# Selective scan block on 8 cores: B and C as broadcast rows, dt*x in PSUM, two of sixteen states with their roles swapped

## Chip, cores and metric

One Trainium2 chip, 8 cores, each with 2 of the 16 images and no exchange between cores. The metric is the device time of the slowest core in microseconds (us). Engines: PE (TensorE), DVE (VectorE), ACT (ScalarE), POOL (GpSimd), SP (SyncE, which only starts DMAs).

## What is computed

A VMamba-like block on x of 16 x 128 x 64 x 64 (float32): a 1x1 convolution to 256 channels, a depthwise 3x3, SiLU, a projection to `xi` and `z` (SiLU on `xi`), a selective scan over the 4096 tokens in both directions, layer norm, a gate with SiLU(z), a projection, a second layer norm, a 1x1 convolution back to 128 channels, and the shortcut. The part that matters here, for each direction k and channel c, with 16 states n:

```python
x_dbl = einsum('bkcl,kdc->bkdl', xs, x_proj_w)        # 16 ranks of dt, 16 rows of B, 16 rows of C
dt = softplus(einsum('bkrl,kcr->bkcl', dt, dt_proj_w) + dt_proj_b)
dA = exp(dt_t[..., None] * A[None])
hs = hs * dA + (dt_t * x_t)[..., None] * B_t[:, :, None, :]
y_t = einsum('bkcn,bkn->bkc', hs, C_t)
```

## The kernel before

The program is written engine by engine, with semaphores; no scheduler moves anything. A core walks 32 steps: 2 images x 2 directions (k) x 8 windows (w) of 512 tokens. The 256 channels are two halves (a = 0, 1) of 128 partitions, so one row of work is 128x512 for one half. Every step has 16 slots, one per state n, and each engine has its own function `step` with a loop over n. All 16 states of a step need the same four things:

- decay = exp(dt * A_n): ACT, `decays` (L968), two instructions of 128x512 into a ring of four slots in SBUF, called two slots ahead of the state that uses them; it waits until the scan four states back is done;
- u = (dt*x) * B_n: DVE, `make_u` (L1236), two instructions into the two PSUM banks `u_bank`; one operand is `dtx` in SBUF, the other `b_bank` in PSUM, in which PE has spread row n of B over 128 partitions (`spread_b`, L576);
- h = scan(decay, u): DVE, `scan` (L1240), two instructions, half 1 first, into a ring of four slots; it waits until POOL has used the slot (h four states back);
- h * C_n: POOL, `hc` (L1346), one instruction of 128x1024; the C rows come from DRAM by broadcast DMAs of two rows each (`load_c`, L942, issued by ACT) and PE adds the products up, turned, in `y_bank` (`add_y`, L513).

In the same slots the next step's dt is prepared: PE `low_ranks` (L545) makes the 112 rows that hold B three times, C and the ranks of dt; ACT and PE split B into three bfloat16 parts (`split_high`, `split_mid`, `split_low` with `subtract`, slots 1 to 3); `dt_proj` and `dt_linear` stand in slots 4 and 5, `dt_softplus` in slot 6; POOL adds (`dt_sum`, L1323, slots 9 and 10) and multiplies with x (`dt_times_x`, L1330, slots 11 and 12) into one of two buffers `dtx`.

Beside that, steps differ in what else they carry. Convolution and projection of later windows: the first 6 steps (image 0, first direction, w = 0 to 5) carry two such units, an "early" and a "late" one, the others at most the late one. The early one has ACT load another function table, apply SiLU to `hidden` in slot 5 and load the table back (L1091, L898, L1093), and again around `xi` and `z` in slot 7 (L1095, L890, L1097). The two layer norms run one and two windows behind, once both directions of a window are there. DVE takes statistics (`norm_stats`, L1207, `norm_moments`), then adds epsilon (`norm_var`, L1220), POOL raises to the power -0.5 (`inverse_root`, L1308), and DVE makes the shift from moments and rstd, both in SBUF (`norm_shift`, L1227); ACT normalizes. Norm 1 has its root after `hc` of slot 5 and its shift in slot 7, between the products and the scans of state 7; norm 2 has its root after `hc` of slot 7 and its shift in slot 9, at the same place. 13 steps carry both norms, 2 norm 1 alone, 1 norm 2 alone; 10 steps carry neither a norm nor an early unit; 6 are the early ones.

What sets the order: every engine follows its own list, and the waits above join them. DVE has the scans and nothing may pass them.

## Time and profile before

| | us |
|---|---|
| median of the runs (2 runs, 2043.9 to 2044.03) | 2043.97 |
| the profiled execution, its own time | 2023.29 |
| its span, slowest core (core 3) | 2021.5 |
| spans of all cores | 2015.2 to 2021.5 |

The profiled execution is 20.7 us (1.0%) below the median of the timed runs, so differences are worked out against its own time and then taken off the median. In a row of the timeline "x2" merges two instructions in a row of the same kind: its start is that of the first, its length runs to the end of the second. Instructions on DVE overlap a little, so the distance from one start to the next is a better price than the mean.

### The profile page before, as it was taken

How to read it: one execution, taken by the hardware profiler on the slowest of the kernel's cores; microseconds unless marked ns; L12 is line 12 of the kernel's file. 1: busy time of each engine (PE TensorE's matmuls, PEld its weight loads, DVE VectorE, ACT ScalarE, POOL GpSimd, SP SyncE). 2: the span in 40 equal slices, each digit the busy share in tenths (PEclk: the TensorE clock that was granted, in tenths of full speed). 3: DMA queues.
4: the chain of work that ended last, by engine and by line, in shares of the span. 5: the costliest groups of instructions: out<-in, count | busy, mean ns of one | idle time of the engine just before them, and what ended most of it. 6: DMA issues, size and time to landing. Idle time of an engine off the chain costs nothing.

```text
span 2021.5 us, 24172 instructions; the slowest of 8 cores (2015.2 to 2021.5 us)
## 1 busy us (share of the span) xinstructions
PE 1663.7 (82%) x7588; PEld 1120.6 (55%) x7588; DVE 1888.3 (93%) x2415; ACT 1291.7 (64%) x2151; POOL 1429.8 (71%) x708
## 2 busy tenths in 40 slices
PE   5799999888888888888888888887777677787775
PEld 5567776665565655565556555554444454454443
DVE  1099999999999999999999999999999999999992
ACT  2477777776667687777777666665455566665653
POOL 0076677777777777777778777777777777778763
PEclk9988899998788999999999877866566687877777
DMA  3333334433333232333333333322223232332220
GB/s 90 101 105 112 94 111 114 116 117 101 98 108 98 94 122 98 106 112 104 122 122 112 96 100 102 98 97 87 81 87 100 76 103 85 106 108 85 91 83 32
DMA packets 116836, 200.92 MB, mean 99 GB/s; under 512 B 47750, under 2 KB 66256, under 8 KB 116708
## 3 DMA queue, kind: packets, MB, share of 16 engines
q10 hardware_dynamic: 37888, 135.28, 21.0%
q1 hardware_dynamic: 78820, 64.10, 11.3%
q8 instruction: 60, 0.98, 0.2%
q14 instruction: 68, 0.56, 0.1%
HBM read 177.32 MB, written 22.02 MB: 99 GB/s over the span
## 4 chain that ended last, share of the span: by engine, by line
DVE 41%; issue 29%; PE 21%; ACT 4%; DMA 2%; POOL 1%; DVEq 1%; SPq 1%; ACTq 0%; POOLq 0%
DVE h L1240 22%; DVE u_bank L1236 16%; PE y_bank L513 5%; PE pre_bank L545 3%; PE post_bank L523 3%; PE pre_bank L567 2%; PE b_bank L576 2%; PE u_bank L523 2%; ACT decay L968 2%; PE post_bank L628 2%; DVE stats L1207 1%; DVE shift L1227 1%; DVEq L171 1%; POOL hc L1346 1%; PE y_bank L606 1%
## 5 line engine op out<-in xcount | busy, mean ns | idle before, releaser
L1346 POOL TENSOR_TENSOR hc<-h,c_rows 128x1024 f32<-128x1024 f32 x512 | 1208.0, 2359 | 465.0 <-DVE h L1240 463.8
L1240 DVE TENSOR_TENSOR_SCAN h<-decay,carry,u_bank 128x512 f32<-128x512 f32 x896 | 1093.2, 1259 | 0.2 <-issue 0.2
L968 ACT ACTIVATE decay<-dt,A 128x512 f32<-128x512 f32 x1024 | 681.9, 717 | 245.5 <-DVE h L1240 242.3
L1236 DVE TENSOR_TENSOR u_bank<-dtx,b_bank 128x512 f32<-128x512 f32 x1024 | 647.2, 675 | 63.4 <-POOL dtx L1330 59.1
L513 PE MATMUL y_bank<-ident,hc 128*128 128x128 f32 x4096 | 677.5, 319 | 8.2 <-POOL hc L1346 6.7
L513 PEld LDWEIGHTS y_bank<-ident,hc 128*128 128x128 f32 x4096 | 541.0, 163 | 178.3 <-issue 149.0
L576 PE MATMUL b_bank<-parts,select 48*128 48x512 bf16 x512 | 228.0, 446 | 299.9 <-DVE u_bank L1236 297.2
L576 PEld LDWEIGHTS b_bank<-parts,select 48*128 48x128 bf16 x512 | 48.5, 95 | 490.4 <-DVE u_bank L1236 382.0
L1240 DVE TENSOR_TENSOR_SCAN h<-decay,u_bank 128x512 f32<-128x512 f32 x128 | 148.4, 1199 | 0.0
L1323 POOL TENSOR_TENSOR dt<-dt_exp,dt_lin 128x512 f32<-128x512 f32 x64 | 81.2, 1270 | 93.6 <-ACT dt_exp L959 93.6
L523 PE MATMUL pre_bank<-x_halo,conv_w 128*128 128x256 f32 x540 | 139.5, 401 | 0.0
L523 PEld LDWEIGHTS pre_bank<-x_halo,conv_w 128*128 128x128 f32 x540 | 104.1, 203 | 13.1
L523 PE MATMUL post_bank<-x_halo,conv_w 128*128 128x256 f32 x432 | 111.3, 407 | 0.0
L950 ACT ACTIVATE dt_exp<-pre_bank,dt_b 128x512 f32<-128x512 f32 x64 | 44.2, 691 | 92.2 <-PE pre_bank L567 92.2
L545 PE MATMUL pre_bank<-xi,low_w 128*112 128x512 f32 x128 | 95.2, 886 | 0.9 <-DMA dt_b<-in_dt_b 0.9
L523 PEld LDWEIGHTS post_bank<-x_halo,conv_w 128*128 128x128 f32 x432 | 84.9, 206 | 12.3 <-issue 1.2
L567 PE MATMUL pre_bank<-low_rows,dt_w 16*128 16x512 f32 x128 | 91.1, 798 | 0.0
L1330 POOL TENSOR_TENSOR dtx<-dt,xi 128x512 f32<-128x512 f32 x64 | 81.4, 1272 | 0.0
L1022 ACT ACTIVATE o<-o,shift,rstd 128x256 f32<-128x256 f32 x64 | 33.3, 592 | 65.7 <-DVE shift L1227 65.7
L628 PE MATMUL post_bank<-out_w,gated 128*128 128x256 f32 x232 | 65.2, 405 | 0.0
L536 PE MATMUL pre_bank<-hidden,in_w 128*128 128x256 f32 x216 | 62.8, 444 | 0.0
L915 ACT COPY low_rows<-pre_bank 48x512 f32<-48x512 f32 x32 | 18.6, 582 | 68.2 <-PE pre_bank L545 67.7
(126 smaller groups left out, 1454.1 us busy)
## 6 DMA issues: line engine op xcount, KB each, us to landing
c_rows<-c_scratch ACTq DMA_DIRECT2D x256, 512.0 KB, 3.8
xi<-xi_scratch SPq DMA_DIRECT2D x32, 512.0 KB, 4.6
xi_scratch<-xi_out SPq DMA_DIRECT2D x32, 256.0 KB, 2.9
z_scratch<-z_out SPq DMA_DIRECT2D x32, 256.0 KB, 2.9
z_in<-z_scratch SPq DMA_DIRECT2D x16, 512.0 KB, 6.5
x_in<-in_x SPq DMA_DIRECT2D x16, 256.0 KB, 6.8
out<-result SPq DMA_DIRECT2D x16, 256.0 KB, 2.1
x_halo<-in_x SPq DMA_DIRECT2D x28, 128.0 KB, 5.8
```

The source lines that it names most:

```text
L513: return mm(out, in_, ident[:, :], is_transpose=True, start=start, stop=True, skip_group_check=True)
L523: last = mm(out, conv_w[:, tap, a * P:(a + 1) * P], x_halo[par][:, dy:dy + ROWS, dx:dx + W], start=(tap == 0), stop=False)
L545: last = mm(pre_bank[0:LOW, :], low_w[:, c, :], xi[par][:, c, :], start=(c == 0), stop=(c == HALVES - 1))
L567: mm(pre_bank[:, :], dt_w[DT_AT:LOW, a * P:(a + 1) * P], low_rows[DT_AT:LOW, :], start=True, stop=True).then_inc(s_dtp, 1)
L576: mm(b_bank[n % 2][:, :], select[:, n, :], parts[par][:, :], start=True, stop=True).then_inc(s_b, 1)
L628: mm(out, gated[:, c, j * P:(j + 1) * P], out_w[:, c, :], start=(c == 0), stop=False)
L968: last = run(decay[:, n % RING, a, :], dt[s % 2][:, a, :], ACT.Exp, scale=A[:, s // WINS % DIRS, a, n:n + 1])
L1236: V.tensor_tensor(u_bank[a][:, :], dtx[par][:, a, :], b_bank[n % 2][:, :], ALU.mult).then_inc(done, 1)
L1240: V.tensor_tensor_scan(h[:, n % RING, a, way], decay[:, n % RING, a, way], u_bank[a][:, way], 0.0 if st.fresh else carry[:, n, a:a + 1], A ...
L1323: G.tensor_tensor(dt[par][:, a, :], dt_exp[:, a, :], dt_lin[:, a, :], ALU.add).then_inc(s_dt, 1)
L1330: G.tensor_tensor(dtx[par][:, a, :], dt[par][:, a, :], xi[par][:, a, :], ALU.mult).then_inc(s_dtx, 1)
L1346: G.tensor_tensor(hc[:, n % RING, :, :], h[:, n % RING, :, :], c_rows[:, n % C_RING, :].rearrange("p (a n) -> p a n", a=1).broadcast_to((P ...
```

## The change

1. B comes to SBUF as C did: `low_w` has 48 rows (ranks, B, C); ACT copies the 48 rows (`copy_low`, slot 1), stores 32 of them to DRAM, and each `load_bc` brings two rows of B and two of C to all 128 partitions (1 MB for the former 512 KB), issued one pair earlier (m = n // 2 + 2). The split, `subtract`, `spread_b`, `select` and `minus` are gone. `dt_proj` and `dt_linear` move to slots 3 and 4, `dt_softplus` to 5.
2. `dtx` is one buffer, and ACT copies it into two PSUM banks (`fill_dtx`, slot 15, once the last products of the step are done; they are the banks that `b_bank` had). DVE's products read dt*x there and B in SBUF.
3. For states 6 and 10 (`SWAPPED`) DVE makes no product. POOL makes u for both halves (`make_u`, 128x1024) into the ring slot of `decay` in SBUF, right after `hc` of slots 3 and 7, and ahead of the root of norm 2 in slot 7. ACT makes the decays of these states in `u_bank` (`swapped_decays`), in the slot before theirs, each half once the scan of the state before has freed its bank. The scan takes its two operands from the other places.

```diff
-LOW = DT_AT + RANK
+LOW = RANK + 2 * STATES
+SWAPPED = (6, 10)
...
-                if n in (2, 3):
-                    subtract(s1, n - 2)
-                if n in (4, 5):
-                    dt_proj(s1, n - 4)
+                if n in (3, 4):
+                    dt_proj(s1, n - 3)
...
+            def load_bc(s1, par, m):
+                act.wait_ge(s_bcst, 16 * (s1 + 1))
+                wait(act, s_hc, s1 * STATES + 2 * m + 2 - C_RING)
+                at = 2 * (m % C_PAIRS)
+                src = bc_dram[par:par + 1, :, 2 * m:2 * m + 2, :].broadcast_to((P, 2, 2, WIN))
+                nc.scalar.dma_start(bc_rows[:, :, at:at + 2, :], src).then_inc(s_bc[m % C_PAIRS], 16)
+
+            def fill_dtx(s1, a):
+                act.wait_ge(s_dtx, HALVES * s1 + a + 1)
+                wait(act, (s_u0, s_u1)[a], plain_before(s1 * STATES))
+                nc.scalar.copy(dtx_bank[a][:, :], dtx[:, a, :]).then_inc(s_fill, 1)
...
+            def swapped_decays(s, n):
+                for a, freed in ((1, s_h1), (0, s_h)):
+                    act.wait_ge(freed, s * STATES + n)
+                    run(u_bank[a][:, :], dt[s % 2][:, a, :], ACT.Exp,
+                        scale=A[:, s // WINS % DIRS, a, n:n + 1]).then_inc(s_sdecay, 1)
...
                     if n + 2 < STATES:
-                        decays(s, n + 2)
+                        if n + 2 not in SWAPPED:
+                            decays(s, n + 2)
+                        if n + 1 in SWAPPED:
+                            swapped_decays(s, n + 1)
...
-                    V.tensor_tensor(u_bank[a][:, :], dtx[par][:, a, :], b_bank[n % 2][:, :], ALU.mult).then_inc(done, 1)
+                    V.tensor_tensor(u_bank[a][:, :], dtx_bank[a][:, :], bc_rows[:, 0, n % C_RING, :], ALU.mult).then_inc(done, 1)
...
+                    rows = decay[:, n % RING, a, way], u_bank[a][:, way]
+                    if n in SWAPPED:
+                        rows = rows[::-1]
+                    V.tensor_tensor_scan(h[:, n % RING, a, way], rows[0], rows[1],
...
+            def make_u(st, n):
+                pool.wait_ge(s_bc[n // 2 % C_PAIRS], 16 * (2 * st.s + n // C_RING + 1))
+                G.tensor_tensor(decay[:, n % RING, :, :], dtx[:, :, :],
+                                bc_rows[:, 0, n % C_RING, :].rearrange("p (a n) -> p a n", a=1).broadcast_to((P, HALVES, WIN)),
+                                ALU.mult).then_inc(s_su, 1)
...
                                     ALU.mult).then_inc(s_hc, 1)
+                    if n + 3 in SWAPPED:
+                        make_u(st, n + 3)
                     if st.post1 and n == 5:
                         inverse_root(0, st.p1)
                     if st.post2 and n == 7:
                         inverse_root(1, st.p2)
```

POOL, slots 1 to 9 of a step that carries both norms (it begins behind a `gated` row of slot 1; `hc` is the product with C). Before:

```order
L1316 TENSOR_TENSOR gated<-gated,z_in 128x2x256
L1346 TENSOR_TENSOR hc<-h,c_rows 128x1024 x4
L1308 TENSOR_TENSOR rstd<-var_eps,minus_half 128x4
L1346 TENSOR_TENSOR hc<-h,c_rows 128x1024 x2
L1308 TENSOR_TENSOR rstd<-var_eps,minus_half 128x4
L1346 TENSOR_TENSOR hc<-h,c_rows 128x1024 x2
L1323 TENSOR_TENSOR dt<-dt_exp,dt_lin 128x512
```

The same engine and slots now, `decay<-dtx,bc_rows` being the new product for states 6 and 10:

```order
L1299 TENSOR_TENSOR gated<-gated,z_in 128x2x256
L1337 TENSOR_TENSOR hc<-h,bc_rows 128x1024 x2
L1318 TENSOR_TENSOR decay<-dtx,bc_rows 128x1024
L1337 TENSOR_TENSOR hc<-h,bc_rows 128x1024 x2
L1291 TENSOR_TENSOR rstd<-var_eps,minus_half 128x4
L1337 TENSOR_TENSOR hc<-h,bc_rows 128x1024 x2
L1318 TENSOR_TENSOR decay<-dtx,bc_rows 128x1024
L1291 TENSOR_TENSOR rstd<-var_eps,minus_half 128x4
L1337 TENSOR_TENSOR hc<-h,bc_rows 128x1024 x2
L1306 TENSOR_TENSOR dt<-dt_exp,dt_lin 128x512
```

The second product stands between `hc` of slot 7 and the root of norm 2.

ACT, slots 4 to 7 of an early step (`hidden` is the SiLU of slot 5; the two `dt_exp<-dt_exp` rows are the softplus). Before:

```order
L968 ACTIVATE decay<-dt,A 128x512 x2
L982 COPY carry<-h 128x4
L1091 ACT_TABLE_LOAD
L898 ACTIVATE hidden<-post_bank 128x512
L1093 ACT_TABLE_LOAD
L950 ACTIVATE dt_exp<-pre_bank,dt_b 128x512
L951 ACTIVATE dt_lin<-pre_bank,dt_b 128x512
L968 ACTIVATE decay<-dt,A 128x512 x2
L942 DMA c_rows<-c_scratch 128x1024
L957 ACTIVATE dt_exp<-dt_exp 128x1024
L959 ACTIVATE dt_exp<-dt_exp 128x1024
L968 ACTIVATE decay<-dt,A 128x512 x2
```

Now, from the same slot on; `u_bank<-dt,A` are the decays of state 6 in PSUM:

```order
L927 ACTIVATE decay<-dt,A 128x512 x2
L947 ACTIVATE u_bank<-dt,A 128x512 x2
L941 COPY carry<-h 128x4
L1060 ACT_TABLE_LOAD
L864 ACTIVATE hidden<-post_bank 128x512
L1062 ACT_TABLE_LOAD
L916 ACTIVATE dt_exp<-dt_exp 128x1024
L918 ACTIVATE dt_exp<-dt_exp 128x1024
L927 ACTIVATE decay<-dt,A 128x512 x2
L895 DMA bc_rows<-bc_scratch 128x2x1024
L927 ACTIVATE decay<-dt,A 128x512 x2
L941 COPY carry<-h 128x4
```

The decays of state 6, which wait for the scans of state 5, now stand ahead of the SiLU, the softplus and the decays of state 8.

## Rows read from the trace of the kernel before

**Rows 1.** The page's busy times by engine, the slowest core.

```profile
PE 1663.7 (82%) x7588; PEld 1120.6 (55%) x7588; DVE 1888.3 (93%) x2415; ACT 1291.7 (64%) x2151; POOL 1429.8 (71%) x708
```

**Rows 2.** Busy time by stretch: length, PE, PEld, DVE, ACT, POOL, clock, DMA share, GB/s.

```profile
480.00:1983.00 1503.00, 1214.88 (x5521) 799.45 (x5521) 1497.94 (x1939) 963.99 (x1623) 1139.30 (x565) 0.81 0.31 99
```

**Rows 3.** The waits of DVE's products: us in total, times, longest.

```profile
DVE u_bank L1236 <- POOL dtx L1330: 59.1, 1, 59.1
...
DVE u_bank L1236 <- PE b_bank L576: 4.3, 4, 1.4
```

**Rows 4.** Groups by line: shapes, count, busy us, mean ns, idle before them.

```profile
L1346 POOL TENSOR_TENSOR hc<-h,c_rows 128x1024 f32<-128x1024 f32 x512 | 1208.0, 2359 | 465.0 <-DVE h L1240 463.8 <-PE y_bank L513 1.2
L1240 DVE TENSOR_TENSOR_SCAN h<-decay,carry,u_bank 128x512 f32<-128x512 f32 x896 | 1093.2, 1259 | 0.2 <-issue 0.2
L968 ACT ACTIVATE decay<-dt,A 128x512 f32<-128x512 f32 x1024 | 681.9, 717 | 245.5 <-DVE h L1240 242.3 <-POOL dt L1323 2.7
L1236 DVE TENSOR_TENSOR u_bank<-dtx,b_bank 128x512 f32<-128x512 f32 x1024 | 647.2, 675 | 63.4 <-POOL dtx L1330 59.1 <-PE b_bank L576 4.3
...
L1007 ACT COPY o<-post_bank 128x512 f32<-128x512 f32 x29 | 17.0, 587 | 44.9 <-PE post_bank L629 43.8
```

**Rows 5.** DVE's timeline in a plain stretch: start us, us, instruction.

```profile
900.77 1.26 DVE L1236 TENSOR_TENSOR u_bank<-dtx,b_bank 128x512 f32<-128x512 f32 x2
901.95 2.44 DVE L1240 TENSOR_TENSOR_SCAN h<-decay,carry,u_bank 128x512 f32<-128x512 f32 x2
904.31 1.26 DVE L1236 TENSOR_TENSOR u_bank<-dtx,b_bank 128x512 f32<-128x512 f32 x2
```

**Rows 6.** DVE's timeline, slots 7 to 9 of a step with both norms.

```profile
942.52 1.41 DVE L1207 BATCH_NORM_STATS2 stats<-o 128x6 f32<-128x256 f32 x4
...
944.26 0.13 DVE L1227 SCALAR_TENSOR_TENSOR shift<-moments,rstd 128x4 f32<-128x4 f32 x1
...
946.72 1.29 DVE L1236 TENSOR_TENSOR u_bank<-dtx,b_bank 128x512 f32<-128x512 f32 x2
...
951.46 1.36 DVE L1227 SCALAR_TENSOR_TENSOR shift<-moments,rstd 128x4 f32<-128x4 f32 x1
952.74 2.44 DVE L1240 TENSOR_TENSOR_SCAN h<-decay,carry,u_bank 128x512 f32<-128x512 f32 x2
```

**Rows 7.** POOL's timeline in the same slots.

```profile
941.51 2.37 POOL L1346 TENSOR_TENSOR hc<-h,c_rows 128x1024 f32<-128x1024 f32 x1 [0.26 <-DVE h L1240]
946.83 2.36 POOL L1346 TENSOR_TENSOR hc<-h,c_rows 128x1024 f32<-128x1024 f32 x1 [2.95 <-DVE h L1240]
949.15 1.00 POOL L1308 TENSOR_TENSOR rstd<-var_eps,minus_half 128x4 f32<-128x4 f32 x1
950.45 2.35 POOL L1346 TENSOR_TENSOR hc<-h,c_rows 128x1024 f32<-128x1024 f32 x1 [0.29 <-DVE h L1240]
```

**Rows 8.** ACT's timeline, slots 5 to 7 of an early step.

```profile
233.00 1.33 ACT L968 ACTIVATE decay<-dt,A 128x512 f32<-128x512 f32 x2
234.22 0.19 ACT L982 COPY carry<-h 128x4 f32<-128x4 f32 x1
234.43 1.28 ACT L1091 ACT_TABLE_LOAD   x1
235.72 0.60 ACT L898 ACTIVATE hidden<-post_bank 128x512 f32<-128x512 f32 x1
...
240.02 1.05 ACT L957 ACTIVATE dt_exp<-dt_exp 128x1024 f32<-128x1024 f32 x1
...
244.79 0.84 ACT L890 ACTIVATE xi_out<-post_bank,in_b 128x256 f32<-128x256 f32 x2
```

**Rows 9.** DVE's timeline around slots 5 and 6 of that early step.

```profile
231.77 2.45 DVE L1240 TENSOR_TENSOR_SCAN h<-decay,carry,u_bank 128x512 f32<-128x512 f32 x2
```

**Rows 10.** The DMA view: ACT's queue (packets, MB, share), and the loads of C.

```profile
q10 hardware_dynamic: 37888, 135.28, 21.0%
...
c_rows<-c_scratch ACTq DMA_DIRECT2D x256, 512.0 KB, 3.8
```

More of the change, by code:

```diff
@@ L160, in carries_for, with swapped_before, plain_before @@
     return carries_before(s) + (n // 2 + 1 if s % WINS < WINS - 1 else 0)
+def swapped_before(count):
+    s, n = divmod(count, STATES)
+    return s * len(SWAPPED) + sum(m < n for m in SWAPPED)
+def plain_before(count):
+    return count - swapped_before(count)
 def blocks_of(window):
@@ L227, in build @@
         dt = [sb(f"dt{i}", [P, HALVES, WIN]) for i in range(2)]
-        dtx = [sb(f"dtx{i}", [P, HALVES, WIN]) for i in range(2)]
-        parts = [sb(f"parts{i}", [SPREAD, WIN], BF16) for i in range(2)]
-        part_high = sb("part_high", [SPREAD, WIN], BF16)
-        part_mid = sb("part_mid", [SPREAD, WIN], BF16)
+        dtx = sb("dtx", [P, HALVES, WIN])
         low_rows = sb("low_rows", [LOW, WIN])
@@ L265, in build @@
             "p (k n) -> p k n", k=KINDS)
-        fc2_b_in = c_rows[:, 0, 0:1]
-        b_bank = [ps(f"b_bank{i}", [P, WIN]) for i in range(2)]
+        fc2_b_in = bc_rows[:, 0, 0, 0:1]
+        dtx_bank = [ps(f"dtx_bank{a}", [P, WIN]) for a in range(HALVES)]
         u_bank = [ps(f"u_bank{a}", [P, WIN]) for a in range(HALVES)]
@@ L296, in build @@
         s_out_st = sem("output_stored")
-        s_b = sem("b_broadcast")
-        s_cst = sem("c_stored")
-        s_c = [sem(f"c_pair{i}_loaded") for i in range(C_PAIRS)]
+        s_bcst = sem("b_and_c_stored")
+        s_bc = [sem(f"b_and_c_pair{i}_loaded") for i in range(C_PAIRS)]
         s_decay = sem("decay_ready")
+        s_sdecay = sem("decay_in_psum_ready")
+        s_su = sem("u_in_sbuf_ready")
         s_u1 = sem("u1_ready")
@@ L326, in build @@
         s_dtx = sem("dtx_ready")
+        s_fill = sem("dtx_in_psum")
         s_conv = sem("conv_ready")
@@ L714, in _ @@
             pe.wait_ge(s_za, AHEAD)
-            spread_b(0, 0, 0)
             def project(st, n):
@@ L735, in step @@
                 for n in range(STATES):
-                    if n + 1 < STATES:
-                        spread_b(s, n + 1, par)
-                    elif not st.last:
-                        spread_b(s + 1, 0, nxt)
-                    after_sums = st.early is None and n in (2, 3, 4, 5)
+                    after_sums = st.early is None and n in (3, 4)
                     if not after_sums:
@@ L1063, in _ @@
             dt_softplus(0)
+            for a in (1, 0):
+                fill_dtx(0, a)
             decays(0, 0)
@@ L1155, in _ @@
             for a in range(HALVES):
-                affine1(end - 1, a, b_bank[a])
+                affine1(end - 1, a, dtx_bank[a])
             for p in (end - 2, end - 1):
@@ L1246, in step @@
                     if n == 0:
-                        dve.wait_ge(s_dtx, HALVES * (s + 1))
-                    dve.wait_ge(s_b, count + 1)
-                    wait(dve, s_h1, count)
-                    make_u(n, 1, s_u1)
-                    wait(dve, s_h, count)
-                    make_u(n, 0, s_u0)
+                        dve.wait_ge(s_fill, HALVES * s + 1)
+                    if n % 2 == 0:
+                        dve.wait_ge(s_bc[n // 2 % C_PAIRS], 16 * (2 * s + n // C_RING + 1))
+                    if n not in SWAPPED:
+                        wait(dve, s_h1, count)
+                        make_u(n, 1, s_u1)
+                        wait(dve, s_h, count)
+                        if n == 0:
+                            dve.wait_ge(s_fill, HALVES * (s + 1))
+                        make_u(n, 0, s_u0)
                     if st.post2:
@@ L1266, in step @@
                             norm_shift(0, st.p1)
-                    dve.wait_ge(s_u1, count + 1)
-                    dve.wait_ge(s_decay, count + 1)
+                    plain = plain_before(count + 1)
+                    if n in SWAPPED:
+                        done = swapped_before(count)
+                        dve.wait_ge(s_su, done + 1)
+                        dve.wait_ge(s_sdecay, HALVES * done + 1)
+                    else:
+                        dve.wait_ge(s_u1, plain)
+                        dve.wait_ge(s_decay, plain)
                     wait(dve, s_hc, count - RING + 1)
@@ L1273, in step @@
                     scan(n, 1, s_h1)
-                    dve.wait_ge(s_u0, count + 1)
+                    if n in SWAPPED:
+                        dve.wait_ge(s_sdecay, HALVES * (done + 1))
+                    else:
+                        dve.wait_ge(s_u0, plain)
                     scan(n, 0, s_h)
@@ L1394, in edge_table @@
     return in_parts(kinds)
-def select_table():
-    table = np.zeros((SPREAD, STATES, P), np.float32)
-    for r in range(SPREAD):
-        table[r, r % STATES, :] = 1
-    return table.reshape(SPREAD, STATES * P)
-def minus_table():
-    table = np.zeros((SPREAD, 2, LOW), np.float32)
-    for i in range(2):
-        for r in range((i + 1) * STATES, SPREAD):
-            table[r, i, r] = -1
-    return table.reshape(SPREAD, 2 * LOW)
 def kernel(**inputs):
```

122 lines of the change are left out of this document (37 added, 85 removed).

## Prediction

> **What bounds the kernel now.** I read the busy times first, then the stretches, then the waits of DVE, and last the timelines of DVE and POOL side by side. DVE is busy 93% of the span, POOL 71%, ACT 64% [rows 1], and between 480 and 1983 us DVE is busy 1497.9 of 1503 us [rows 2]. From its first product on it waits for next to nothing: 59.1 us once, before that product, and 4.3 us in four waits for B, all of them in the early steps [rows 3]. So the time is DVE's list, end to end, and a microsecond taken from the list counts in full as long as no other engine's result comes late. Two of its scans take 2.36 us from start to start and two products 1.18, 3.54 for a state [rows 5]. POOL and ACT wait for DVE 463.8 and 242.3 us [rows 4]: that is their slack as a sum. The question is where it stands, since the change ties both closer to DVE.
>
> **What is taken away.** DVE loses the two products of states 6 and 10 in each of 32 steps: 64 pairs x 1.18 = 75.5 us. PE loses `spread_b` and the two `subtract`, ACT three casts; neither is waited for outside the early steps, so this is worth only the 4.3 us. Gross: 79.8 us.
>
> **What is added, operation by operation.** DVE's remaining products swap their kinds of operand (dt*x from PSUM, B from SBUF). Before they too read one from each; I take the same 675 ns. The trace has no such row; the ends are 587 (ACT's copy of this shape) and 1259 (the scan, one operand from each) [rows 4]. The swapped scan reads its decay from PSUM and u from SBUF: again one of each, 1259 by the same row; the ends are the same. ACT's exponential into PSUM: between 587 and 717, taken as 0.64 us apart in a pair. POOL's product for both halves has the shape of `hc`, 2.36 us; 64 of them add 151 us to 1429.8, 1581 of some 2000, not the bound. ACT's `fill_dtx`, 2 x 0.6 us, starts when the products of state 15 are done and has the two scans (2.36) above it: hidden, as long as ACT has come to slot 15. At the very start nothing hides it; the decays of state 0 stand behind it, 0.5 to 1.5 us once, taken as 0.5 because PE's and ACT's work ahead of it gets shorter.
>
> A load of B and C is 1 MB. ACT's queue used 21.0% of 2021.5 us for 135.28 MB [rows 10], 3.1 us per MB on all 16 engines; a load of 512 KB lands after 3.8 us, 1.6 of it transfer, so I estimate 2.2 + 3.3 = 5.5 us, with 3.8 and 7.6 as ends. The tightest is the pair of states 10 and 11: it is issued in slot 6, about 2 to 2.7 us after the scans of state 5 (behind the first softplus instruction), and POOL asks for it after `hc` of state 7, 8.4 us after them at the earliest. It is there in time.
>
> **GpSimd and the shift.** This is the largest loss. DVE's `norm_shift` is a 128x4 instruction. At 944.26 it takes 0.13 us: POOL's last product had ended at 943.88. At 951.46 it takes 1.36 us and ends at 952.82: POOL's product, started at 950.45, ends at 952.80 [rows 6, 7]. In every step with norm 2 the pattern is the same, 14 times. So this instruction, which reads moments and rstd from SBUF, stands still while POOL's product runs, and the scan behind it starts 6.0 us after the products of state 8 (952.74 - 946.72).
>
> Now put zero at the end of the scans of state 5, in a step with both norms. POOL: `hc` 0.16 to 2.5, root of norm 1 to 3.5, then `hc` of state 6 at once, since DVE has left out two products and is done with state 6 at 2.4: 3.5 to 5.9. DVE: scans to 2.4, products of 7 to 3.6, statistics 1.74 (942.52 to 944.26) to 5.3; the shift then finds POOL busy until 5.9, where before it found it idle. Loss 0.5 us. The scans of 7 end at 8.2. POOL: `hc` 8.4 to 10.7, the new product to 13.1, the root to 14.1, `hc` of state 8 from 14.1 to 16.5 without a gap. DVE would come to the shift of norm 2 at 13.0. It waits for the root until 14.1, and then for POOL's product until 16.5; the scans of 9 start 8.2 us after the products of 8 and not 6.0. Loss 2.15 us. Of the 2.36 gained nothing is left in these steps.
>
> The Trainium skill has the rule ("SBUF — State Buffer", "Who interferes with whom"): a DVE instruction with two SBUF inputs and a GpSimd instruction that reads SBUF exclude each other for the whole instruction, whoever is first. The two shifts agree with it. By the same rule the DVE instructions with at most one SBUF input (the `memset`, the statistics, and all products and scans of the changed kernel) do not wait; if the `memset` of slot 5 did, the sum would be some 1.1 us worse in 15 steps, 16 us.
>
> Sum over the 32 steps: at slot 9, 14 x 2.15 = 30.1; at slot 7, 13 x 0.5 = 6.5, and in the two steps with norm 1 alone 2 x 0.95, since the shift comes right behind the products there and POOL has just begun: 8.4 in all.
>
> **ACT in the early steps.** `swapped_decays` waits for the scans of state 5, and ACT, which was ahead, has to do everything behind it after that. The scans of state 5 start at 231.77 and end at 234.13 [rows 9]; ACT's decays of state 7 run to 234.33 [rows 8], so the first half of the decays of state 6 is ready at 234.95 and DVE stands 0.8 us. From its second half to the first half for state 10 ACT has: carry 0.19, table 1.28, SiLU 0.60, table 1.28, softplus 2.1, decays of 8 and 9 2.55, carry 0.19, table 1.28, xi and z 1.6, table 1.28, decays of 11 1.23, 0.64: 14.2 us. Counted from DVE's start on state 6 that is 0.65 + 14.2 = 14.9; DVE comes to state 10 at 2.36 + 3 x 3.54 = 13.0. It stands 1.9 us more. Loss 2.7 us in each of 6 early steps: 16.2. In the other steps there are no table loads at this place and the decays of 8 are done some 5 us after the scans of 5, against 7.1.
>
> At the end of a step with both norms the normalization of norm 2 follows the decays of state 10 now and is some 3 us later against the scans of 9; ACT's last affine and `fill_dtx` then end at about 19.4 us after the scans of 9, and DVE is through state 15 at 20.1. That fits, with 0.7 us to spare.
>
> **The sum.** 79.8 - 30.1 - 8.4 - 16.2 - 0.5 = 24.6 us. Profiled execution 2023.3 - 24.6 = 1998.7; median 2043.97 - 24.6 = 2019.4, called 2020. Most of this comes from the 10 plain steps.
>
> **Rivals.**
> *The port is free when the root is done.* If DVE's shift gets in between the root and `hc` of state 8, the scans of 9 start at 14.3 and slot 9 costs nothing: 30.1 us more, 1990. For it: DVE's instruction is queued and ready. Against: after its roots and products POOL starts the next a few hundredths before the last has ended (946.83 + 2.36 = 949.19, next at 949.15) [rows 7], and its input is long there.
> *Nothing of all this comes late.* 79.8 - 0.5: 1965. For it: the slack as a sum. Against: the timelines above.
> *The products or scans cost more in their new form.* 896 products, 128 swapped scans; each 0.03 us on a product costs 27 us and takes the gain away: 2045. For it: no row of that form. Against: one operand from each memory before and after.
> *The loads come late, slower than before.* The place is POOL's product for state 10, which holds back `hc` and the swapped scan. A load issued 2.0 to 2.7 us after state 5 that lands after L us stalls DVE from about L = 8.4 on (2.4 for the product, against 13.0), by L - 8.4 in each of 26 steps, and more in the early ones. From L = 11 it is 68 us, 2088. For it: the eight cores read 1 MB each at the same time, twice as much as now, and the DMA share rises from 0.31 to over 0.5. Against: today's 3.8 us. It decides from three times today's.
> *It does not do what it says* would be that DVE's list is no shorter; the order of the instructions rules that out.
>
> **How the numbers follow.** Forecast 0.50; port free 0.16; nothing late 0.09; dearer forms 0.14; loads late 0.11. A run within 2% of before (2003 to 2085, about what a measurement of this kernel can tell from no change) has the forecast but for 0.04, most of the dearer forms and half of the loads. Faster by over 2%: port free and nothing late, 0.25 less 0.01 for their edge, and 0.04: 0.28. Slower by over 2%: half of the loads and 0.01 of the forms, 0.06. Same: 0.66. The range reaches down to the free port and up past the dearer forms by a little: 1987 to 2048.
>
> **What would show it.** In the changed trace: the shift of norm 2 some 2.4 us or more including the wait for rstd, ending with POOL's `hc` of state 8, in 14 steps; the shift of norm 1 ending with POOL too; swapped scans of 1.26 us, products of 0.68; DVE waits for ACT's decays in the early steps only, 2 to 3 us a step; loads landing after 5 to 6 us; plain steps 2.36 us shorter. Wrong: shifts of 0.13 us, a wait at slot 0 for `fill_dtx`, or waits for `bc_rows`.

## The result, and the profile after

The changed kernel took 2060.46 us in the median of 11 runs (2049.90 to 2078.68), beside 2036.18 for the kernel before on the same chip (10 runs, 2021.00 to 2044.03). The ratio is 1.0135 with a 95% interval of 1.0092 to 1.0178: slower by about 1.4%, where 24.6 us less had been forecast. (The ratio compares undisturbed executions of both, so it is not that of the two medians.) The profiled execution took 2073.87 us; its cores span 2038.9 to 2072.1 us, where the kernel before had 2021.5 on its slowest. So there are two things to explain: why even the quickest core is 17 us above before, and what spreads the others over 33 us.

The page's busy times of the changed kernel, slowest core (core 2), against [rows 1]:

```profile
PE 1438.2 (69%) x7012; PEld 1084.2 (52%) x7012; DVE 1845.7 (89%) x2287; ACT 1275.1 (62%) x2117; POOL 1573.1 (76%) x772
```

DVE is busy for 42.6 us less and takes 50 us longer. Its list did get shorter; it stands still between entries. The same stretch as [rows 2] shows it: 75.0 of 1503 us idle, where it was 5.1, with the DMA share twice as high:

```profile
480.00:1983.00 1503.00, 1013.20 (x4954) 754.92 (x4953) 1427.97 (x1778) 934.22 (x1571) 1218.32 (x599) 0.77 0.60 166
```

The granted clock of PE is lower here, 0.77 for 0.81 [rows 2], but that is not the cause: e2 below has 0.78 in the same stretch and takes as long as the kernel before.

The groups by line, to set against [rows 4]:

```profile
L1211 DVE TENSOR_TENSOR_SCAN h<-decay,carry,u_bank 128x512 f32<-128x512 f32 x784 | 956.4, 1261 | 12.8 <-ACT carry L941 12.2 <-issue 0.4
...
L1204 DVE TENSOR_TENSOR u_bank<-dtx_bank,bc_rows 128x512 f32<-128x512 f32 x896 | 569.0, 680 | 57.9 <-ACT dtx_bank L901 57.9
...
L1318 POOL TENSOR_TENSOR decay<-dtx,bc_rows 128x1024 f32<-128x1024 f32 x64 | 151.0, 2359 | 64.3 <-DMA bc_rows<-bc_scratch 64.2
...
L1211 DVE TENSOR_TENSOR_SCAN h<-u_bank,carry,decay 128x512 f32<-128x512 f32 x112 | 137.5, 1269 | 58.2 <-ACT carry L941 41.2 <-POOL decay L1318 16.9
...
L1195 DVE SCALAR_TENSOR_TENSOR shift<-moments,rstd 128x4 f32<-128x4 f32 x32 | 48.3, 1509 | 17.7 <-POOL rstd L1291 17.7
```

A product takes 680 ns (675 before), a swapped scan 1269 (1259), POOL's product 2359: the new forms cost nothing worth naming. The idle time stands before the swapped scans, and what ended it is `carry`, a copy of 0.18 us on ACT that the prediction named only in ACT's own sum. The shifts, 23.9 us in all before, are at 48.3 (37.8 on core 0). DVE's waits and two waits of other engines, the same core (us, times, longest):

```profile
PE pre_bank L544 <- DMA dt_b<-in_dt_b: 87.6, 14, 10.3
POOL decay L1318 <- DMA bc_rows<-bc_scratch: 64.2, 18, 7.5
DVE h L1211 <- ACT carry L941: 63.2, 63, 2.7
...
DVE u_bank L1204 <- ACT dtx_bank L901: 57.9, 1, 57.9
...
DVE shift L1195 <- POOL rstd L1291: 17.7, 22, 1.1
...
DVE h L1211 <- POOL decay L1318: 16.9, 7, 3.5
```

The 57.9 us are the start, which had 59.1 [rows 3]. DVE waits 58.5 to 67.7 us for the carry on every core, in 61 to 68 places, mostly 0.9 to 1.0 us at each swapped state; the wait for POOL's product is 17 us on cores 2 and 3, and 0 to 2.4 on the others.

**The carry.** The copy keeps the last column of the scans of states 2 and 3 (in slot 9: of 6 and 7) before the scan four states on overwrites their ring slot, so state 6 (10) has to wait for it. ACT's timeline in slot 5 of a plain step, and DVE's in slots 5 and 6 beside it:

```profile
1332.76 0.69 ACT L947 ACTIVATE u_bank<-dt,A 128x512 f32<-128x512 f32 x1 [3.71 <-DVE h L1211]
1333.93 0.69 ACT L947 ACTIVATE u_bank<-dt,A 128x512 f32<-128x512 f32 x1 [0.48 <-DVE h L1211]
1334.56 0.18 ACT L941 COPY carry<-h 128x4 f32<-128x4 f32 x1
```

```profile
1331.45 2.44 DVE L1211 TENSOR_TENSOR_SCAN h<-decay,carry,u_bank 128x512 f32<-128x512 f32 x2
1334.87 1.28 DVE L1211 TENSOR_TENSOR_SCAN h<-u_bank,carry,decay 128x512 f32<-128x512 f32 x1 [0.97 <-ACT carry L941]
```

The second half of the swapped decays can only start when the second scan of state 5 is done, 1333.89; it takes 0.69, and the carry stands behind it in ACT's list: it ends at 1334.74, and state 6 starts at 1334.87. In the kernel before, the copy stood behind the decays of state 7, which do not wait for the scans of state 5. ACT, then DVE, in the same slot of the same step:

```profile
1288.96 0.19 ACT L982 COPY carry<-h 128x4 f32<-128x4 f32 x1
```

```profile
1288.95 2.45 DVE L1240 TENSOR_TENSOR_SCAN h<-decay,carry,u_bank 128x512 f32<-128x512 f32 x2
```

It was done at 1289.15, more than 2 us before the scans of state 5 ended, and DVE had two products (1.18 us) to make after them [rows 5]. The change did two things at this place: it put the copy behind work that waits for the scans of state 5, and it took away the two products, 1.18 us, which would have covered the 0.85 us by which it now comes after them. Of the 1.18 us gained, 0.97 went back. Two plain steps of the changed kernel have no carry copy at all, as they are the last window of a direction (steps 7 and 23); on core 0 both take 54.2 us, the full 2.4 less than before, where six others take 56.40.

**The port.** Slots 7 to 9 of a step with both norms, to set against [rows 6] and [rows 7]; DVE, then POOL:

```profile
1805.35 0.13 DVE L1195 SCALAR_TENSOR_TENSOR shift<-moments,rstd 128x4 f32<-128x4 f32 x1
...
1813.57 2.30 DVE L1195 SCALAR_TENSOR_TENSOR shift<-moments,rstd 128x4 f32<-128x4 f32 x1 [0.94 <-POOL rstd L1291]
1815.79 2.44 DVE L1211 TENSOR_TENSOR_SCAN h<-decay,carry,u_bank 128x512 f32<-128x512 f32 x2
```

```profile
1810.23 2.34 POOL L1318 TENSOR_TENSOR decay<-dtx,bc_rows 128x1024 f32<-128x1024 f32 x1
1812.54 1.00 POOL L1291 TENSOR_TENSOR rstd<-var_eps,minus_half 128x4 f32<-128x4 f32 x1
1813.52 2.33 POOL L1337 TENSOR_TENSOR hc<-h,bc_rows 128x1024 f32<-128x1024 f32 x1
```

At slot 9 it is as forecast: the shift waits for the root, finds POOL's next product already under way at 1813.52, and ends with it at 1815.87. From the scans of state 8 to those of state 9 it takes 6.79 us where it took 4.81. At slot 7 the shift is free (0.13): DVE comes there 1 us later than forecast, because it has stood for the carry, and POOL's product (1802.61 to 1804.98) is over.

**Late loads.** In steps 11 to 14 (of 0 to 31) core 2 takes 69.6 to 71.1 us from first scan to first scan, where an undisturbed step of that kind takes 63.1 (61.4 before). Step 11 shows the chain; PE, ACT, POOL and DVE, a line or two each:

```profile
739.15 3.46 PE L544 MATMUL pre_bank<-xi,low_w 128*48 128x512 f32 x4 [10.28 <-DMA dt_b<-in_dt_b]
```

```profile
742.65 0.58 ACT L881 COPY low_rows<-pre_bank 48x512 f32<-48x512 f32 x1 [7.45 <-PE pre_bank L544]
```

```profile
743.81 4.68 POOL L1337 TENSOR_TENSOR hc<-h,bc_rows 128x1024 f32<-128x1024 f32 x2 [3.10 <-PE y_bank L512]
756.02 2.35 POOL L1318 TENSOR_TENSOR decay<-dtx,bc_rows 128x1024 f32<-128x1024 f32 x1 [7.53 <-DMA bc_rows<-bc_scratch]
```

```profile
747.33 2.45 DVE L1211 TENSOR_TENSOR_SCAN h<-decay,carry,u_bank 128x512 f32<-128x512 f32 x2 [2.00 <-ACT carry L941]
...
758.47 2.46 DVE L1211 TENSOR_TENSOR_SCAN h<-u_bank,carry,decay 128x512 f32<-128x512 f32 x2 [3.51 <-POOL decay L1318]
```

The window load's last part (`dt_b`), issued by SyncE at 724.57, is there at 739; PE stands 10.3 us at the product for ranks, B and C, with the sums of y queued behind it; ACT waits 7.5 us at the copy of the 48 rows, and with it come late the decays, the carry (DVE stands 2.0 us for it) and the issue of the next B and C loads behind it on ACT. The rows of states 6 and 7 are issued at 743.75, some 5 us later against the scans than in an undisturbed step, and land 12.2 us after that; POOL waits 7.5 us for them at its product for state 6, and DVE 3.5 us for POOL. Last, POOL's lateness reaches the shift of slot 7: the root ends only when DVE has come, and the shift then stands for the whole next product, 2.31 us at 764.02. It does so in steps 11 to 15 on core 2, nowhere on core 0. The DMA view, against [rows 10]:

```profile
q10 hardware_dynamic: 71168, 270.55, 48.9%
...
bc_rows<-bc_scratch ACTq DMA_DIRECT2D x256, 1024.0 KB, 7.9
```

A load of twice the size lands after 7.9 us in the median on this core, where 5.5 had been estimated and 7.6 was the upper end. On all eight cores it is 6.6 to 7.9 us, and half the size took 3.7 to 4.5. The queue's time per MB is 3.75 us here (48.9% of 2072.1 us for 270.55 MB) and was 3.14 on core 3 [rows 10], but 3.79 on core 6 of the kernel before (25.4% of 2020.7 us for 135.28 MB): the cores differ by as much, so that a MB costs more in large loads is not shown.

### The profile page after: what moved, and what is told of

It is laid out like the page before. It is cut to its first block and busy times, and to the rows that moved or that the text cites. A ratio compares the mean times of both kernels' runs of the same rounds, so it can differ in the third digit from the quotient of the medians.

```text
span 2072.1 us, 22630 instructions; the slowest of 8 cores (2038.9 to 2072.1 us)
## 1 busy us (share of the span) xinstructions
PE 1438.2 (69%) x7012; PEld 1084.2 (52%) x7012; DVE 1845.7 (89%) x2287; ACT 1275.1 (62%) x2117; POOL 1573.1 (76%) x772
## 3 DMA queue, kind: packets, MB, share of 16 engines
q10 hardware_dynamic: 71168, 270.55, 48.9%
## 5 line engine op out<-in xcount | busy, mean ns | idle before, releaser
L1337 POOL TENSOR_TENSOR hc<-h,bc_rows 128x1024 f32<-128x1024 f32 x512 | 1205.2, 2358 | 306.5 <-DVE h L1211 278.5
L1211 DVE TENSOR_TENSOR_SCAN h<-decay,carry,u_bank 128x512 f32<-128x512 f32 x784 | 956.4, 1261 | 12.8 <-ACT carry L941 12.2
L927 ACT ACTIVATE decay<-dt,A 128x512 f32<-128x512 f32 x896 | 590.5, 713 | 126.6 <-DVE h L1211 115.6
L1204 DVE TENSOR_TENSOR u_bank<-dtx_bank,bc_rows 128x512 f32<-128x512 f32 x896 | 569.0, 680 | 57.9 <-ACT dtx_bank L901 57.9
L947 ACT ACTIVATE u_bank<-dt,A 128x512 f32<-128x512 f32 x128 | 87.8, 689 | 275.6 <-DVE h L1211 275.4
L1318 POOL TENSOR_TENSOR decay<-dtx,bc_rows 128x1024 f32<-128x1024 f32 x64 | 151.0, 2359 | 64.3 <-DMA bc_rows<-bc_scratch 64.2
L544 PE MATMUL pre_bank<-xi,low_w 128*48 128x512 f32 x128 | 104.5, 966 | 127.6 <-DMA dt_b<-in_dt_b 87.6
L1211 DVE TENSOR_TENSOR_SCAN h<-u_bank,carry,decay 128x512 f32<-128x512 f32 x112 | 137.5, 1269 | 58.2 <-ACT carry L941 41.2
L512 PE MATMUL post_bank<-ident,o 128*128 128x128 f32 x116 | 28.7, 396 | 121.3 <-ACT o L988 121.3
L512 PEld LDWEIGHTS post_bank<-ident,o 128*128 128x128 f32 x116 | 21.5, 212 | 129.0 <-issue 128.8
```

The source lines that it names most:

```text
L512: return mm(out, in_, ident[:, :], is_transpose=True, start=start, stop=True, skip_group_check=True)
L544: last = mm(pre_bank[0:LOW, :], low_w[:, c, :], xi[par][:, c, :], start=(c == 0), stop=(c == HALVES - 1))
L927: last = run(decay[:, n % RING, a, :], dt[s % 2][:, a, :], ACT.Exp, scale=A[:, s // WINS % DIRS, a, n:n + 1])
L947: run(u_bank[a][:, :], dt[s % 2][:, a, :], ACT.Exp, scale=A[:, s // WINS % DIRS, a, n:n + 1]).then_inc(s_sdecay, 1)
L1204: V.tensor_tensor(u_bank[a][:, :], dtx_bank[a][:, :], bc_rows[:, 0, n % C_RING, :], ALU.mult).then_inc(done, 1)
L1211: V.tensor_tensor_scan(h[:, n % RING, a, way], rows[0], rows[1], 0.0 if st.fresh else carry[:, n, a:a + 1], ALU.mult, ALU.add).then_inc(do ...
```

## The experiments

Twelve kernels, each timed beside the kernel before on its own chip (medians of before: 2021.0 to 2022.3). Ratios are to that kernel, with the 95% interval.

### One edit at a time on the changed kernel

**e1: the carry copy first.**

```diff
-                            swapped_decays(s, n + 1)
+                            keep_carry(st, n)
+                            swapped_decays(s, n + 1)
-                    if n % 2 == 1:
+                    if n % 2 == 1 and n + 1 not in SWAPPED:
```

> The changed kernel with one move on ACT: in slots 5 and 9 the copy of the carries (0.2 us, keep_carry) stands ahead of the swapped decays instead of behind them. Theory A (the carry behind the swapped decays is what took the gain back: DVE waited 63.2 us for it in 63 places on core 2): DVE's waits for the carry fall to under 5 us, plain steps from 55.6 to about 54.3 us, the whole 50 to 60 us shorter than the changed kernel, about 2005 us. Rival B (the carry only hides the wait for the decays in PSUM, which come as late): the wait moves to ACT's decays, gain under 15 us, about 2048 us. Rival C (late loads are all that matters): no gain, 2060 us.

Measured: 2036.05 us, 1.0057 (1.0021 to 1.0093), spans 2000.6 to 2018.0 in the profiled execution. By the ratios that is 16 us below the changed kernel, where theory A asked for 50 to 60 and rival B for under 15. DVE's wait for the carry falls to 21.4 us on core 5, the slowest, not to under 5, and it does not move to the decays as B has it (0.5 us); plain steps take 54.2 us for 56.40, the 2.2 us per step are there. But the time as a whole is higher than this saving asks for.

**e2: no swapped states** (`SWAPPED = ()`; rows by DMA and dt*x in PSUM alone).

> The changed kernel with an empty list of swapped states: B and C as rows by DMA and dt*x in PSUM alone, DVE makes all 16 products. Theory A: the list of DVE is as long as before (about +75 us against the changed kernel), the waits for the carry (-60), for GpSimd's product (-15) and the collisions of the shift (-28) go; what is left against the kernel before is what the doubled loads cost by coming late: 2036 to 2060 us, with the excess on some cores only. Rival D (a product with dt*x from PSUM, or a load of 1 MB, is itself dearer in every step): all cores and all plain steps longer than before by over 1 us, 2070 us or more.

Measured: 2022.07 us, 1.0006 (0.9976 to 1.0035), below both expectations. Its loads land as late (8.0 us in the median) and PE waits 58.3 us for `dt_b`, but of all this one wait of 3.4 us reaches DVE, in step 17. The first two parts of the change are neutral as long as DVE makes all products.

**e3: B loaded in the first step only.** B of the 31 later steps is left out, so the loads have 512 KB from then on. The result is not that of the kernel; only the time is of use, here and in e7 and e6.

```diff
-                src = bc_dram[par:par + 1, :, 2 * m:2 * m + 2, :].broadcast_to((P, 2, 2, WIN))
+                lo = 0 if s1 == 0 else 1
+                src = bc_dram[par:par + 1, lo:2, 2 * m:2 * m + 2, :].broadcast_to((P, 2 - lo, 2, WIN))
...
```

> The changed kernel, but the rows of B are loaded in the first step only (later steps use those again, so their B is not the step's own), each later load is 512 KB of C as before. Theory A: only the late loads go: loads land after about 4 us, GpSimd's product waits for no load, PE does not wait 87 us for the window's loads, the spread between cores shrinks, every step with both norms takes 63.1 us; the slowest core falls by 10 to 35 us to about 2035 to 2040 us, and the 60 us of carry waits stay. Rival C (the loads are the whole loss): 1980 to 2000 us.

Measured: 2042.02 us, 1.0101 (1.0086 to 1.0116), spans 2033.8 to 2039.1. With small loads no core runs away, though PE still waits 32.2 us for `dt_b`, and the kernel is still 1% slower than before. DVE's waits on core 7:

```profile
DVE h L1212 <- ACT carry L942: 59.8, 65, 1.1
...
DVE shift L1196 <- POOL rstd L1292: 16.8, 17, 1.1
```

**e4: carry copy and root of norm 2 first** (e1, and in slot 7 on POOL the root ahead of the product of state 10). The expectations of e6, e8 and e12 call this root, `inverse_root(1, ...)` in the program, that of norm 1; it is the same one, in slot 7.

```diff
+                    if st.post2 and n == 7:
+                        inverse_root(1, st.p2)
                     if n + 3 in SWAPPED:
                         make_u(st, n + 3)
...
-                    if st.post2 and n == 7:
-                        inverse_root(1, st.p2)
```

> As e1, and on GpSimd the root of norm 2 in slot 7 stands ahead of the product for state 10. Theory A (the shift of norm 2 waits for the root and then for the port until hc of state 8 ends): the shift now finds rstd there and waits only for GpSimd's product, scans of state 9 start about 2.3 us earlier in 14 steps: 25 to 33 us less than e1, about 1975 us. Rival E (GpSimd keeps the port from product to product, a waiting DVE instruction does not get in between): the shift ends with hc of state 8 as before, no gain over e1.

Measured: 2015.60 us, 0.9939 (0.9900 to 0.9979). By the ratios that is 24 us less than e1, just short of the 25 to 33 expected, and the time is 40 us above the 1975 that rested on e1's expectation. The shift of slot 9 takes 1.02 us and ends with POOL's product before `hc` of state 8, so rival E is out. Undisturbed steps with both norms take 59.1 us, 61.4 with the carry alone first. But core 0 spans 1970.9 us and core 5 2021.3; on core 5 PE waits 99.5 us for `dt_b` and POOL 78.2 for B rows. With DVE quicker, the late loads cost more here.

### The two costs with the loads out of the way

**e7: e3 with the carry copy first** (B of later steps left out).

> The changed kernel with the carry copy ahead of the swapped decays, and B's rows loaded in the first step only (left out: B of the 31 later steps, so the load of each step is 512 KB as before). Against the run with B loaded once and the carry copy where the change has it (2042 beside 2022): if the carry copy costs 1.0 us at each swapped state (theory A), 50 to 60 us less, 1982 to 1992, spans of the eight cores within 10 us of each other. If the waits only move to the port or to GpSimd's decays (theory B): 2015 to 2035.

Measured: 2001.63 us, 0.9908 (0.9872 to 0.9944), all cores within 4 us (1995.9 to 1999.8): 39 us less than e3 by the ratios. DVE's wait for the carry falls from 59.8 to 18.5 us, 41 less. What was expected was 50 to 60 less: that took the carry's cost for 1.0 us at all 64 places, but 13 waits are left: one in each of the six early steps, at state 8 (1.6 to 1.9 us, 10.4 in all), and seven at state 14 in steps 10 to 17 (8.1 in all).

**e6: e7 with the root first** (B of later steps left out).

> The same with the root of norm 1 ahead of the product of state 10 on GpSimd in slot 7 (left out: B of the 31 later steps). If the root's place in slot 7 costs 2 us in each step with norm 2 (theory A): 25 to 35 us less than its sister without that edit, 1952 to 1965, and all eight cores within 10 us, since late loads are what spread them in the run with the full loads (1971 to 2021). If the late loads have nothing to do with B's rows (theory B): the spread of some 50 us between cores stays, and the time is near 2005.

Measured: 1969.36 us, 0.9746 (0.9713 to 0.9780), cores 1961.3 to 1966.5. That is 32 us below e7. From the scans of state 8 to those of 9 it takes 4.48 us for 6.79: 14 times 2.31 is 32.3. The time is 4 to 17 us above what was expected, the saving within it (25 to 35), since e7 was 10 us above its own range already.

### The window load

SyncE issues the store of an output window in slot 12 at the end of a step's list, and the next step's window load stands behind it. In the next kernels the store is held back until that load is issued.

**e8: e4 with that order.**

```diff
+                if held:
+                    store_out(*held.pop())
...
                 if st.post2:
-                    store_out(st.p2, st.p2 // WINS, WINS - 1 - st.p2 % WINS)
+                    held.append((st.p2, st.p2 // WINS, WINS - 1 - st.p2 % WINS))
...
```

> The changed kernel with the carry copy and the root of norm 1 first, full loads, and on SyncE's queue the store of the output window held back until the next step's window load has been issued, so that this load no longer waits for slot 12 of the step. If the late steps 10 to 14 start with the window load behind the store (theory A): 1975 to 1990, spans within 20 us of each other, and TensorE's wait for dt_b under 30 us. If it is the size of the loads alone that makes them late (theory B): 2005 to 2020, spread and waits as in the run without this edit.

Measured: **1975.76 us, 0.9766 (0.9738 to 0.9795)**, spans 1962.4 to 1975.0, the quickest of all kernels here that compute the whole, and below both kernels of the case. PE's wait for `dt_b` and POOL's for B rows, core 2:

```profile
PE pre_bank L550 <- DMA dt_b<-in_dt_b: 8.1, 1, 8.1
```

```profile
POOL decay L1325 <- DMA bc_rows<-bc_scratch: 45.9, 21, 6.1
```

The loads still land after 7.4 us and POOL still waits for them, but at DVE 10.6 us of it arrive, all at state 10. e8 is 6 us above e6, which has no B to load.

**e10: the kernel before with that order.**

> The kernel before with that reordering of SyncE's queue alone. Theory A: no late window load reaches DVE in the kernel before (DVE waits for almost nothing), so 2018 to 2024, ratio 0.998 to 1.002, and what the reordering gave in the changed kernel is a repair of the change's loads. Theory B: the gain is one of the reordering and has nothing to do with the change: 1995 to 2010.

Measured: 2021.68 us, 0.9992 (0.9955 to 1.0030). Nothing to be had there.

**e11: the changed kernel with that order alone.**

> The changed kernel with that reordering of SyncE's queue alone (carry copy and root where the change has them). Theory A: it takes away the late steps 10 to 14, which on the profiled core cost some 7 us each over the undisturbed step, and leaves the carry copy and the port: 2025 to 2040, about the 2042 of the run with B loaded once. Theory B, size of the loads: 2050 to 2065.

Measured: 2049.53 us, 1.0109 (1.0073 to 1.0146), spans 2039.3 to 2047.7. In microseconds that is 10 above what theory A asked for, at the lower edge of theory B's range. Yet the spread over the cores is gone (8 us for 33) and steps 11 to 14 take 63.1 to 64.6 us on core 2, so the edit does take away late steps, as theory A has it. In the timed runs there may have been less of them to take away than on the profiled core: the ratios of the two kernels, 1.0135 and 1.0109, can't be told apart.

**e12: e11 with the carry copy first.**

> The changed kernel with SyncE's reordering and the carry copy first; the root of norm 1 stays behind the product of state 10. It stands between the run with the reordering alone (ratio 1.0109) and the one with all three edits (0.9766). If the three costs add once the window load is early (theory A): the carry copy gives 38 to 45 us, as it did with B loaded once (1.0101 to 0.9908), and the root the rest, so a ratio of 0.989 to 0.995, 2000 to 2012 us beside some 2022. If with full loads only both edits together bring the gain (theory B, as the run with the carry copy alone, 1.0057, would have it): a ratio of 1.000 to 1.008.

Measured: 2018.60 us, 0.9984 (0.9958 to 1.0009), spans 2001.6 to 2020.9. Between the two theories, and both missed. Core 6 shows why; POOL, then DVE:

```profile
1077.96 2.35 POOL L1325 TENSOR_TENSOR decay<-dtx,bc_rows 128x1024 f32<-128x1024 f32 x1 [2.15 <-DMA bc_rows<-bc_scratch]
1080.27 1.01 POOL L1298 TENSOR_TENSOR rstd<-var_eps,minus_half 128x4 f32<-128x4 f32 x1
1081.24 2.34 POOL L1344 TENSOR_TENSOR hc<-h,bc_rows 128x1024 f32<-128x1024 f32 x1
```

```profile
1081.31 2.29 DVE L1202 SCALAR_TENSOR_TENSOR shift<-moments,rstd 128x4 f32<-128x4 f32 x1 [3.26 <-POOL rstd L1298]
```

The root stands behind a product that waits for a load, so each late load goes on to DVE's shift at full length (3.26 us here, 0.95 undisturbed). With the root first (e8) only `hc` of state 8 and state 10 are behind the same wait, and DVE comes to state 10 later than to the shift. So the root's place costs more with full loads than without. From e11 to e12 the ratio falls by 0.0125 and from e12 to e8 by 0.0218; without B loads it is 0.0193 (e3 to e7) and 0.0162 (e7 to e6). The sums, 0.0343 and 0.0355, agree: 69 and 72 us.

### Swapped states without the large loads

**e5: the kernel before with the swapped states alone.** PE spreads B as before, and C comes by DMA as before (the expectation has PE spread both, which the kernel does not do); only B's rows 6 and 10 come by DMA (512 KB once a step); carry copy and root first.

```diff
+SWAPPED = (6, 10)
...
+            def load_b(s1, par):
+                act.wait_ge(s_bst, 16 * (s1 + 1))
+                wait(act, s_su, len(SWAPPED) * s1)
+                lo, hi = SWAPPED
+                src = b_dram[par:par + 1, lo:hi + 1:hi - lo, :].broadcast_to((P, 2, WIN))
+                nc.scalar.dma_start(b_rows[:, :, :], src).then_inc(s_brow, 16)
```

> The kernel before with the swapped states alone: GpSimd makes the scan input of states 6 and 10 from two B rows that a DMA spreads (512 KB once per step), their decays go to PSUM, the carry copy stands ahead of them on ACT and the root of norm 2 ahead of GpSimd's product; TensorE spreads B and C for all other states as before. If swapping itself is the gain and what cost time in the changed kernel is the order and the 1 MB loads (theory A): 64 products of 1.18 us less is -75, the port keeps some 15 to 25 of it, so 1965 to 1980 us against some 2022, a ratio of 0.97 to 0.98, and DVE's wait for the carry copy under 10 us. If scans from swapped operands or GpSimd's products slow DVE whatever the order is (theory B): 2010 to 2025. If the spread of B by TensorE now ends last, since DVE comes to a state sooner (theory C): 1990 to 2010, with DVE waits for TensorE's B banks over 20 us.

Measured: 1991.19 us, 0.9847 (0.9814 to 0.9880), and **e9**, the same with SyncE's order:

> The kernel before with the swapped states alone (as in the run at 1991 beside 2021), and SyncE's store held back until the next window load is issued. With the window load early, that run's DVE waits for the carry copy (26.8 us), which a late TensorE behind dt_b makes (51.1 us), and for TensorE's B banks (19.1 us) should shrink: theory A 1962 to 1975 us, beside 1975.8 for the changed kernel with carry copy, root and window load first. Theory B, that these waits come from GpSimd's product beside the spread of B: 1985 to 1992.

Measured: 1988.38 us, 0.9790 (0.9718 to 0.9862), spans 1973.2 to 1981.7. Both medians miss what was expected of theory A by 11 and 13 us, and lie in the range of a rival: e5 in that of theory C (PE's spread of B ends last), whose sign, over 20 us of DVE's waits for B's banks, it just misses with 19.1; e9 in that of theory B (1985 to 1992). The swap is a gain on its own; of DVE's waits the one for B's banks went from 19.1 us (e5, core 0) to 5.7 (e9, core 4), the one for the carry stayed, 26.8 and 27.5. One term is known: in the early steps the scans of state 8 start 6.5 us after those of 7 (5.3 in e8), in six steps 7 us. The rest of the difference between these two and e8 isn't explained; e9's interval reaches e8's.

## Why the prediction was wrong

**The step that failed** is the lateness behind `swapped_decays` on ACT, put at nothing outside the early steps. The prediction asked whether what stands behind it in ACT's list comes late, but only for decays; of the carry copy it counted the 0.19 us and not the scan that waits for it. Its look at ACT's slack in the other steps ("the decays of 8 are done some 5 us after the scans of 5") looked at the wrong customer. Shown by e3 to e7, where this copy alone is moved: 39 us by the ratios, 41 in DVE's waits. On the plain steps, from which "most of this" was to come, 2.36 us were forecast and 0.22 measured (56.40 for 56.62). With the carry first they give 2.38, as the two without a copy do in the changed kernel itself.

**The loads** were the second miss: they stand at nothing in the sum, on a landing of 5.5 us, and 6.6 to 7.9 were measured. The rival looked at POOL's product for state 10, with a threshold of 8.4 us. There DVE waits for POOL in the changed kernel only now and then (3.6 us in steps 3, 4 and 7 of core 2), and in e8 and e12 a little more (10.6 and 11.4 us); in the late steps 11 to 14 it is the product for state 6 (13.3 us in all), whose rows are issued late and land late. The rival did not see that the window load, on another queue, would be late too, nor that PE's y sums, ACT's copy and its next loads stand behind that. How much this costs depends on what else is slow: about 7 us in the changed kernel (ratio 1.0135 to e3's 1.0101, intervals that overlap) with up to 33 on one profiled core, and 39 us once carry and root were repaired (e4 to e6, 0.0193). e2 shows that the large loads cost nothing while DVE makes all products, and e8 that the order of SyncE's queue does most of it: 35 us from e4 to e8 (0.9939 to 0.9766), of 39. That the carry's wait of 1 us at each swapped state hides part of the lateness in the changed kernel is my reading of it; no run tests it by itself.

**The port at slot 9** was right in mechanism and nearly in size: 2.15 us forecast, 1.98 measured between the scans of 8 and 9, in all 14 steps, and the edit that avoids it gives 32 us. Its rival, a port free when the root is done, is out. The Trainium skill's rule ("SBUF — State Buffer", "Who interferes with whom") held here for both kinds: the shift of slot 9, with two SBUF inputs, ended with POOL's product each time, and the `memset`, with none, took 0.06 us at 1094.79 on core 2, while POOL's product ran from 1093.58 to 1095.95.

**The port at slot 7** was forecast at 0.5 us and measured at nothing in undisturbed steps but two (0.5 us in steps 15 and 31 on core 0, which have no carry to wait for), since the carry's wait had moved DVE behind POOL. That slot 7 cost so little is luck, as one miss hid it. Where the wait is gone the cost comes back: 0.51 us at 1839.96 in e8, ending with POOL's product, and 2.1 and 2.3 us in the two steps with norm 1 alone, for 1.4 before, close to the 0.95 more that were forecast for each. Of the 8.4 us forecast for slot 7 e8 pays some 7, and the changed kernel hardly 1.

**The early steps** were forecast to lose 2.7 us each against a full gain, that is to take 56.95. They take 57.2 in the changed kernel, of which some is the carry of the swapped slots; with it first (e7), 56.43. So 2.2 us a step are held back, 13 us in all, not 16.2. The place is another than forecast, though: nothing is lost at state 6 (0.8 forecast), 1.7 us are a wait for the carry copy at state 8, behind the table loads of slot 5, and some 0.4 are lost at state 10, where 1.9 of waiting for decays were forecast.

**Forms, fill, start** held: no dearer product or scan (rival out), no wait for `fill_dtx` but the first, 57.9 us for 59.1.

**The sum redone**, on the quickest cores of the profiled execution (2038.9): 79.8 gross, less 59 for the carry (core 0: 59.4), 28 at slot 9 (14 x 1.98), 5 for 896 products 5 ns longer each, 2 for POOL's product: 14 us slower than before, where 17.4 was measured against before's slowest core. The waits for the carry include those of the early steps. Core 2 adds 33, for the most part late loads. The forecast took its 24.6 us off a median of 2043.97 us, which later runs of the kernel before did not bear out (2021.0 to 2022.3 in the medians of the experiments), so its rivals are judged by their distance from before. "Nothing of all this comes late" asked for 79.3 us less. e6 comes nearest, with 51.7 less and the B loads left out; what is missing is the early steps' 13, slot 7's 7, 5 for the products, and small terms. e8, with all loads, has 45 less.

## What to carry to other kernels

When a change takes work off the engine that bounds, ask what that work would still have covered, and go down the whole list of each helper behind the point where it now has to wait: the shortest instruction there, here a copy of 0.18 us, is as good a bottleneck as the longest. Put what the bounding engine waits for first on each queue, above all ahead of anything that itself waits for a DMA. And costs of lateness need not add: the repair of one can be eaten by the next until the last is out, so judge a ladder of repairs by its end, and by both orders if there is room: the two of the three edits that were run alone left 1.0057 and 1.0109, all three together 0.9766.

## What the runs showed of the hardware

Where the shift comes to the port decides more than whether POOL is busy. In e8 it arrives while POOL's product is running and gets in at that product's end, though another is queued right behind (DVE, then POOL):

```profile
1847.54 1.02 DVE L1202 SCALAR_TENSOR_TENSOR shift<-moments,rstd 128x4 f32<-128x4 f32 x1
```

```profile
1846.19 2.35 POOL L1325 TENSOR_TENSOR decay<-dtx,bc_rows 128x1024 f32<-128x1024 f32 x1
1848.50 2.35 POOL L1344 TENSOR_TENSOR hc<-h,bc_rows 128x1024 f32<-128x1024 f32 x1
```

The one that waits for POOL's own semaphore, as in the changed kernel, comes 0.05 us after POOL has started the next product (1813.52 and 1813.57) and stands for all of it. So in these traces the shift that depends on the POOL instruction just ended pays for the whole next one (2.29 to 2.32 us), and the same shift with its input ready beforehand pays for what is left of the one under way (1.02).

The second: for twice the bytes the loads took 1.6 to 2.1 times as long to land, core by core, where the estimate of a fixed part and one in proportion to the bytes had 5.5 for 3.8, 1.45 times. 512 KB landed after a median of 3.7 to 4.5 us on the eight cores of the kernel before, 4.5 and 4.0 in e3 and e7; 1 MB after 6.6 to 7.9 on those of the changed kernel and 7.4 to 8.8 on the slowest cores of the runs with large loads (e8 and e11 the ends). In the bad steps of core 2 `dt_b`, a constant of 1 KB at the end of the window load on SyncE's queue, landed 11.8 to 14.4 us after its issue, where it took 4.7 to 5.4 in the same steps before. Whose bytes it waited for is not shown.
